# One gather in 56 replaced by row-by-row transfers from the sync and scalar queues in a GNN layer on one Trainium2 core

## The chip, the cores and the metric

The kernel runs on one core of one Trainium2 chip. The metric is device time in microseconds of one execution. Engines are named as in the profile: PE is TensorE, DVE is VectorE, ACT is ScalarE, POOL is GpSimd, SP is the sync engine; SPq, ACTq and DVEq are their sequencers.

## The reference

The input is a graph of 3125 nodes with 256 features each and 50,000 edges, sorted by destination. The kernel computes a GNN layer with a residual and then 30 steps of an FFN with a residual.

```python
def gnn(x, row, col, edge_weight, W_self, W_neigh, bias):       # x: layernorm of the nodes
    weighted = x[row] * edge_weight[:, None]
    num = segment_sum(weighted, col, num_segments=N)
    wsum = maximum(segment_sum(edge_weight, col, num_segments=N), 1e-8)
    out = x @ W_self.T + (num / wsum[:, None]) @ W_neigh.T + bias
    return out / maximum(norm(out, axis=-1, keepdims=True), 1e-12)

def ffn_step(h):                                                # 30 times
    h = h + 0.01 * tanh(h)
    h = h * sigmoid(h)
    h = layernorm(h, ln_w, ln_b)
    return einsum('bsc,dc->bsd', h, W) + b

x = x + gnn(layernorm(x), src, dst, edge_weight, ...)
x = x + ffn(layernorm(x))
```

## The kernel before

It has three stages. **Start:** x is loaded, normalized, and its rows are written to a scratch tensor in DRAM, `ln1_dram`, by seven transfers of SP (L334, semaphore `s_ln1w`). The edge lists are transposed so that edge k of a half group lies on partition k; `srcT` holds the source nodes as integers.

**Edge loop:** the edges are cut into 196 groups of 256, each group into two halves of 128 edges. A body of the loop takes 14 groups, so there are 14 bodies (`BODIES`) and 28 gathers in each. The tile `gath` has 28 slots (`RING`), one for each half group of a body.
- POOL gathers one slot after the other (L374): one indirect DMA fetches 128 rows of 1 KB from `ln1_dram` by 128 indices in `idx`, and raises the slot's own semaphore `s_g[r]`.
- `idx` is filled in seven segments of four slots (`SEG`). DVE copies the next body's segment into it after each second group (L707), which raises `s_idx`; as the copy stands behind the group's addition, it also tells that TensorE is done with the four slots. POOL waits for `s_idx` ahead of each segment.
- DVE makes for each group a one-hot tile that is scaled by the edge weights (L663). PE multiplies the gathered rows with it (L880, `window`): four products of 128 x 128 by 128 x 64 in f32. DVE adds the result into `numT` at a column that it reads from a table (L669). At the start of each body PE and DVE load 28 registers from that table (L683, L901). A group whose destinations span more than 64 nodes has further windows.
- Woven into each body are two tiles of x @ W_self.T: ACT copies a tile to `row_slot` (L468), PE transposes it after the third and the tenth group (L825, `self_transposes`), ACT copies the transposes to `lnT` (L470), PE multiplies two groups later (L894, `self_product`), and DVE adds the bias (L675).

**After the loop:** num @ W_neigh.T (L928), the norms, and the 30 FFN steps. SP has nothing to do in the edge loop and after it until it writes the results (L338).

The order of work on each engine is the order of its program; the only planning is by semaphores. All 28 slots are filled by the same queue, and a slot is filled for the next body as soon as its segment of `idx` is written.

Of the kernel before, what the change touches and what calls it, by code (L numbers as in the profile page):

```python
# [36 lines left out]
def gnn_ffn_kernel(nc, x, src, dst, edge_weight, w_self, w_neigh, gnn_bias, ln_w, ln_b, w_ffn, b_ffn, out):  # L37
    N, C = x.shape
# [6 lines left out]
    P = 112  # L45
    PJ = P // 4
    NT = -(-N // P)
    KC = C // 128
    GT = 4
    NG = NT // GT  # L50
# [6 lines left out]
    EG = 256  # L57
# [6 lines left out]
    RG = RING // 2  # L64
    SEG = 4
    SEGS = RING // SEG
    BODIES = GROUPS // RG
# [3 lines left out]
    ln1_dram = nc.dram_tensor("ln1_scratch", [NT * P, C], F32, kind="Internal").ap()  # L71

    with ExitStack() as ctx:
        def sb(name, shape, dt=F32):
            return ctx.enter_context(nc.sbuf_tensor(name, shape, dt))

        def sem(name):
            return ctx.enter_context(nc.semaphore(name))
# [5 lines left out]
        work = work_all[0:P, :, :]  # L84
        gath = sb("gath", [128, RING, C])
        row_slot = sb("row_slot", [P, 2, C])
        lnT = sb("lnT", [128, 2, KC, P])
# [24 lines left out]
        idx = sb("idx", [128, RING], I32)  # L112
        onehot = sb("onehot", [128, 2, 2, W])
        touch = sb("touch", [128, 1])
        touched = sb("touched", [128, 1])
        ident = sb("ident", [128, 128])
        ones_c = sb("ones_c", [128, 2, 32])
# [35 lines left out]
        psA = ps[:, 0:3, :]  # L153
# [24 lines left out]
        s_ln1v = sem("ln1_last_group_made")  # L178
        s_ln1w = sem("ln1_in_dram")
# [4 lines left out]
        s_row = sem("row_slot_filled")  # L184
        s_xT = sem("ln1_transposed")
        s_xTe = sem("ln1T_evicted")
        s_self = sem("self_product")
        s_selfe = sem("self_summed")
        s_idx = sem("indices_ready")
        s_g = [sem(f"gathered_{r}") for r in range(RING)]  # L190
        s_oh = sem("onehot_ready")
        s_go = sem("gathers_go")
        s_win = sem("window_product")
        s_num = sem("window_added")
        s_pad = sem("padding_made")
        s_xoh = sem("extra_onehot_ready")
        s_xwin = sem("extra_window_product")
# [46 lines left out]
        NA = 5  # L244
# [3 lines left out]
        def rows_of(g):  # L248
            return slice(g * GT, (g + 1) * GT)
# [42 lines left out]
            return stats[:, r, :].rearrange("p (b y) -> p b y", y=32)[:, :, row]  # L292

        RUNS = [(0, BODIES, 2)]
        TRANSPOSE_AT, PRODUCT_AT, SUM_AT = (2, 9), (4, 11), (5, 12)

        def load_edges(eng, table, tile, s):


            full = table[0:RQ * EG].rearrange("(r k) -> r k", k=EG)  # L300
            eng.dma_start(tile[0:RQ, 0, :], full).then_inc(s, 16)
            rest = table[RQ * EG:(GROUPS - 1) * EG].rearrange("(r k) -> r k", k=EG)
            eng.dma_start(tile[0:PA, 1, :], rest[0:PA, :]).then_inc(s, 16)
            eng.dma_start(tile[PA:RQ - 1, 1, :], rest[PA:RQ - 1, :]).then_inc(s, 16)
            tail = table[(GROUPS - 1) * EG:E].rearrange("(a k) -> a k", a=1)
            eng.dma_start(tile[RQ - 1:RQ, 1, 0:LAST], tail).then_inc(s, 16)
# [5 lines left out]
        @block.sync  # L312
        def _(sp):
            for g in range(NG):
                sp.dma_start(x_sb[0:PA, rows_of(g), :], row_blocks(x)[0:PA, rows_of(g), :]).then_inc(s_x[g], 16)
            load_edges(sp, dst, small_i, s_dst)
            fill_edges(sp, dst, small_i, s_dst)
            sp.wait_ge(s_dve, 1)
            load_edges(sp, edge_weight, rows_w, s_wts)
            for m, w in enumerate((w_self, w_neigh, w_ffn)):  # L320
                sp.dma_start(w_raw[:, m, :, :], w.rearrange("(k p) c -> p k c", p=128)).then_inc(s_par, 16)
            sp.dma_start(lnw_bc[:], ln_w.rearrange("(a c) -> a c", a=1).broadcast_to([128, C])).then_inc(s_par, 16)
            sp.dma_start(bias_bc[:], gnn_bias.rearrange("(a c) -> a c", a=1).broadcast_to([P, C])).then_inc(s_par, 16)
            sp.dma_start(bff_bc[:], b_ffn.rearrange("(a c) -> a c", a=1).broadcast_to([P, C])).then_inc(s_par, 16)
            sp.dma_start(lnb_col[:], ln_b.rearrange("(k p) -> p k", p=128), allow_slow_non_contiguous=True).then_inc(s_par, 16)
            sp.dma_start(bff_col[:], b_ffn.rearrange("(k p) -> p k", p=128), allow_slow_non_contiguous=True).then_inc(s_par, 16)

            ln1_out = ln1_dram.rearrange("(p t) c -> p t c", t=NT)
            for g in range(NG):
                if g < NA:  # L330
                    sp.wait_ge(s_ln1, (g + 1) * GT)
                else:
                    sp.wait_ge(s_ln1v, (g - NA + 1) * GT)
                sp.dma_start(ln1_out[:, rows_of(g), :], work[:, rows_of(g), :]).then_inc(s_ln1w, 16)  # L334

            for g in range(NG):
                sp.wait_ge(s_res, 2 * g + 2)
                sp.dma_start(row_blocks(out)[0:PA, rows_of(g), :], x_sb[0:PA, rows_of(g), :]).then_inc(s_out, 16)  # L338
                sp.dma_start(row_blocks(out)[PA:PB, rows_of(g), :], x_sb[PA:PB, rows_of(g), :]).then_inc(s_out, 16)
                if g == LASTG:  # L340
                    sp.dma_start(last_partition(out), x_sb[PB:P, 0:REST, :]).then_inc(s_out, 16)
            sp.wait_ge(s_out, 16 * (2 * NG + 1))
            sp.wait_ge(s_ln1w, 16 * NG)

        @block.gpsimd
        def _(pool):
# [11 lines left out]
            for g in range(NG):  # L358
                rows = rows_of(g)
# [5 lines left out]
                nc.gpsimd.tensor_scalar(shift[:, rows], sd[:, rows], -1.0, SHIFT, ALU.mult, ALU.add).then_inc(s_rec, 1)  # L365

            pool.wait_ge(s_ln1w, 16 * NG)
            with pool.Fori(0, BODIES) as i:
                for seg in range(SEGS):

                    pool.wait_ge(s_idx, i * SEGS + (seg + 1))
                    pool.sem_inc(s_go, 1)
                    for r in range(seg * SEG, (seg + 1) * SEG):
                        nc.gpsimd.indirect_dma_start(  # L374
                            out=gath[:, r, :], out_offset=None, in_=ln1_dram[:, :],
                            in_offset=bass.IndirectOffsetOnAxis(ap=idx[:, r:r + 1], axis=0)).then_inc(s_g[r], 16)


            def layer_step(g):
# [55 lines left out]
        def _(act):  # L435
# [25 lines left out]

            for first, end, tiles in RUNS[0:2]:
                act.wait_ge(s_ln1v, (NG - NA) * GT)
                with act.Fori(first, end) as i:
                    for u in range(tiles):
                        nc.scalar.copy(row_slot[:, u, :], work[:, bass.ds(i * 2 + u, 1), :].rearrange("p a c -> p (a c)")).then_inc(s_row, 1)  # L468
                        act.wait_ge(s_xT, i * 2 + (u + 1))
                        nc.scalar.copy(lnT[:, u, :, :], psA[:, u, 0:KC * P].rearrange("p (k n) -> p k n", k=KC)).then_inc(s_xTe, 1)  # L470


            def squares(g):
# [66 lines left out]
        def _(dve):  # L540
# [139 lines left out]
            make_onehot(onehot[:, 0, :, :], 0, None, s_oh)  # L680
            for first, end, tiles in RUNS:
                with dve.Fori(first, end) as i:
# [140 lines left out]
        def _(pe):  # L823
# [48 lines left out]
            entry = [pe.alloc_register(f"tensor_entry_{n}") for n in range(2 * RG)]  # L872
            pe.reg_mov(extra, 0)

            def window(j, s):

                for c in range(KC):
                    for h in range(2):
                        rows = gath[:, 2 * j + h, c * 128:(c + 1) * 128]
                        mm = nc.tensor.matmul(psB[:, j % 2, c * W:(c + 1) * W], rows, onehot[:, j % 2, h, :],  # L880
                                              start=(h == 0), stop=(h == 1))
                mm.then_inc(s, 1)
# [13 lines left out]
                mm.then_inc(s_self, 1)  # L896

            pe.wait_ge(s_num, 1)
            for first, end, tiles in RUNS:
                with pe.Fori(first, end) as i:  # L900
                    pe.load(entry, tab[0:1, bass.ds(i * RG, RG), :].rearrange("a g b -> a (g b)"))  # L901
                    for j in range(RG):
                        g = i * RG + j
                        for h in range(2):
                            pe.wait_ge(s_g[2 * j + h], i * 16 + 16)
                        pe.wait_ge(s_oh, g * 2 + 2)
                        window(j, s_win)
                        count = pe.snap(entry[2 * j + 1], min_val=1, max_val=SPAN // W)
                        with pe.If(count > 1):
                            with pe.Fori(1, count) as k:  # L910
                                pe.wait_ge(s_xoh, pe.snap(extra, min_val=0, max_val=GROUPS * SPAN // W) * 2 + 2)
                                window(j, s_xwin)
                                pe.reg_add(extra, extra, 1)
                        if j in TRANSPOSE_AT[0:tiles]:
                            self_transposes(i * 2 + TRANSPOSE_AT.index(j), TRANSPOSE_AT.index(j))
                        if j in PRODUCT_AT[0:tiles]:
                            self_product(i * 2 + PRODUCT_AT.index(j), PRODUCT_AT.index(j))


# [127 lines left out]
```

## Time and profile before

| | us |
|---|---|
| median of 3 runs | 1390.27 (1390.03 to 1390.48) |
| the profiled execution | 1389.26 |
| its span, first to last instruction | 1387.4 |
| POOL busy over the span | 1150.7 (83%) |
| PE busy over the span | 1201.6 (87%) |
| DVE busy over the span | 1009.2 (73%) |
| ACT busy over the span | 774.3 (56%) |

The shares are averages over stages of different kinds: the edge loop lies between about 31 and 527 us of the span, the FFN behind it. Times in the rows are microseconds from the start of the span; "idle before" is how long the engine had sat when the instruction began, and the name behind the arrow is what ended that. "issue" there means that nothing the profile shows was waited for.

### The profile page before, as it was taken

Reading aid. Unit: us, or ns where it says so; the run is one execution under the profiler, and the core shown is the slowest. Engines: PE = TensorE matmul, PEld = TensorE weight load, DVE = VectorE, ACT = ScalarE, POOL = GpSimd, SP = SyncE. Lnnn points to the kernel's source line nnn. Section 1 sums busy time; section 2 is a strip of 40 time slices with the busy share of each in tenths; the row PEclk is TensorE's granted clock in tenths of the full one; section 3 lists DMA queues with packets and bytes.
Section 4 is the critical chain, followed back from the end, with each engine's and each line's share of the span. In section 5 each row is a group of like instructions: output and inputs, shape, how many; then the busy total and the mean of one; then the engine's idle time right before and its main releaser. Section 6 shows DMA issues by size and latency. Waiting matters only on the chain.

```text
span 1387.4 us, 33310 instructions
## 1 busy us (share of the span) xinstructions
PE 1201.6 (87%) x10912; PEld 865.6 (62%) x10913; DVE 1009.2 (73%) x1937; ACT 774.3 (56%) x1533; POOL 1150.7 (83%) x1336
## 2 busy tenths in 40 slices
PE   0788787878788787589999999999999999999997
PEld 0777776777777677455555555555555555555556
DVE  8443333333333336789999999999999999999986
ACT  4100000000000003879989989989999999999982
POOL 4777777777777773599999999999999999999996
PEclk9655555555555559799999999999999999999999
DMA  8333333333333330000000000000000000000003
GB/s 242 105 107 107 104 106 107 104 106 107 105 106 107 104 106 12 1 2 2 0 0 0 0 0 0 0 0 0 0 0 0 0 0 0 0 0 0 0 1 94
DMA packets 24244, 63.64 MB, mean 46 GB/s; under 512 B 7561, under 2 KB 9268, under 8 KB 24150
## 3 DMA queue, kind: packets, MB, share of 16 engines
q0 software_dynamic: 18816, 51.41, 12.9%
q1 hardware_dynamic: 4894, 10.72, 2.6%
q10 hardware_dynamic: 442, 0.65, 0.2%
q14 instruction: 78, 0.64, 0.2%
q8 instruction: 14, 0.23, 0.1%
HBM read 56.33 MB, written 6.41 MB: 45 GB/s over the span
## 4 chain that ended last, share of the span: by engine, by line
PE 48%; POOL 25%; issue 14%; ACT 5%; DVE 4%; DMA 1%; DVEq 1%; POOLq 1%; ACTq 0%
PE ps L953 26%; POOL gath L374 19%; PE ps L825 8%; PE ps L994 7%; PE ps L880 5%; ACT numT L505 4%; POOL rstep L414 3%; PE ps L894 1%; PE ps L969 1%; DMA x_sb<-in_x_dram 1%; DVE y_sb L723 1%; POOL vstep L411 1%; DVE x_sb L730 1%; POOL vstep L409 1%; DMA gath<-ln_scratch,idx 1%
## 5 line engine op out<-in xcount | busy, mean ns | idle before, releaser
L374 POOL DMA_INDIRECT gath<-ln_scratch,idx x392 | 371.9, 949 | 125.9 <-issue 120.1
L880 PE MATMUL ps<-onehot,gath 128*128 128x64 f32 x1568 | 338.3, 401 | 94.6 <-DVE onehot L663 64.0
L880 PEld LDWEIGHTS ps<-onehot,gath 128*128 128x128 f32 x1568 | 329.0, 313 | 114.2 <-DVE onehot L663 76.5
L419 POOL TENSOR_TENSOR gath<-work,iota_f 128x896 f16<-128x896 f32 x210 | 398.3, 1897 | 0.7 <-DVE iota_f L793 0.7
L953 PE MATMUL ps<-iota_f,w 128*128 128x448 f16 x1624 | 374.3, 353 | 0.0
L495 ACT ACTIVATE gath<-ps,bcol 128x448 f32<-128x448 f32 x406 | 254.8, 628 | 78.2 <-PE ps L953 77.9
L470 ACT COPY lnT<-ps 128x224 f32<-128x224 f32 x28 | 9.7, 346 | 455.8 <-PE ps L825 455.8
L505 ACT ACTIVATE numT<-gath,bcol 128x448 f32<-128x448 f32 x406 | 246.7, 657 | 0.0
L953 PEld LDWEIGHTS ps<-iota_f,w 128*128 128x128 f16 x1624 | 159.1, 98 | 114.0 <-issue 0.7
L782 DVE TENSOR_TENSOR work<-numT,ps 128x896 f32<-128x896 f32 x210 | 225.0, 1072 | 6.1 <-PE ps L825 6.1
L414 POOL TENSOR_TENSOR rstep<-vstep,mhalf 128x4 f32<-128x4 f32 x210 | 212.3, 1011 | 17.5 <-POOL vstep L411 2.2
L793 DVE TENSOR_TENSOR iota_f<-numT,ps 128x896 f16<-128x896 f32 x210 | 225.3, 1073 | 0.0
L763 DVE TENSOR_TENSOR gath<-ps,gath 128x896 f32<-128x896 f32 x210 | 221.1, 1053 | 2.8 <-ACT gath L495 2.8
L953 PE MATMUL ps<-gath,w 128*128 128x448 f16 x812 | 220.1, 353 | 0.0
L669 DVE TENSOR_TENSOR numT<-numT,ps 128x128 f32 x196 | 56.4, 288 | 179.5 <-PE ps L880 179.3
L663 DVE TENSOR_SCALAR onehot<-iota_f,dstT,wT 128x64 f32<-128x64 f32 x394 | 107.9, 332 | 91.1 <-issue 81.5
L825 PE MATMUL ps<-ident,rstep 128*128 128x128 f32 x840 | 137.4, 286 | 28.8 <-POOL rstep L414 28.8
L825 PEld LDWEIGHTS ps<-ident,rstep 128*128 128x128 f32 x840 | 86.7, 137 | 68.1 <-POOL rstep L414 37.0
L953 PEld LDWEIGHTS ps<-gath,w 128*128 128x128 f16 x812 | 79.6, 98 | 74.4 <-issue 0.4
L994 PE MATMUL ps<-numT,ones_c 128*32 128x112 f32 x2640 | 98.4, 267 | 7.4 <-ACT gath L516 3.8
L994 PE MATMUL ps<-gath,ones_c 128*32 128x112 f32 x2520 | 100.6, 262 | 1.1 <-ACT gath L518 0.7
L778 DVE STREAM_TRANSPOSE stats<-ps 128x128 f32<-128x128 f32 x210 | 65.4, 312 | 48.8 <-PE ps L994 43.5
(124 smaller groups left out, 1098.7 us busy)
## 6 DMA issues: line engine op xcount, KB each, us to landing
gath<-ln_scratch,idx POOLq DMA_INDIRECT x392, 2.7
ln_scratch<-work SPq DMA_DIRECT2D x7, 448.0 KB, 6.3
x_sb<-in_x_dram SPq DMA_DIRECT2D x7, 384.0 KB, 7.8
out_dram<-x_sb SPq DMA_DIRECT2D x7, 384.0 KB
x_sb<-in_x_dram ACTq DMA_DIRECT2D x7, 60.0 KB, 8.0
out_dram<-x_sb SPq DMA_DIRECT2D x7, 60.0 KB
w_raw<-in_L_gnn_W_self_dram SPq DMA_DIRECT2D x1, 256.0 KB, 11.5
w_raw<-in_L_gnn_W_neigh_dram SPq DMA_DIRECT2D x1, 256.0 KB, 11.7
```

Source lines behind the costliest of these rows:

```text
L374: nc.gpsimd.indirect_dma_start(out=gath[:, r, :], out_offset=None, in_=ln1_dram[:, :], in_offset=bass.IndirectOffsetOnAxis(ap=idx[:, r:r + ...
L414: nc.gpsimd.tensor_tensor(rstep[:, r, :], vstep[:, r, :], mhalf[:, :], ALU.pow).then_inc(s_rs, 1)
L419: nc.gpsimd.tensor_tensor(loT[:, g, :, :], hnT[:, g, :, :], hiT[:, g, :, :], ALU.subtract).then_inc(s_lo, 1)
L495: nc.scalar.activation(uT[:, i % 2, c, :], psZ[:, (i % 2) * KC + c, 0:B], ACT.Tanh, bias=zero_col[:, 0:1] if first else bcol[:, c:c + 1], ...
L505: nc.scalar.activation(sT[:, (i - 1) % NG, c, :], uT[:, (i - 1) % 2, c, :], ACT.Silu, bias=zero_col[:, 0:1] if first else bcol[:, c:c + 1] ...
L763: nc.vector.tensor_tensor(uT[:, i % 2, :, :], psZ[:, (i % 2) * KC:(i % 2 + 1) * KC, 0:B], uT[:, i % 2, :, :], ALU.add).then_inc(s_u, 1)
L782: nc.vector.tensor_tensor(strips(hnT[:, g, :, :]), strips(sT[:, g, :, :]), factors(r), ALU.mult).then_inc(s_hn, 1)
L793: nc.vector.tensor_tensor(strips(hiT[:, g, :, :]), strips(sT[:, g, :, :]), factors(r), ALU.mult).then_inc(s_hi, 1)
L825: return nc.tensor.transpose(o, i, ident[0:n, 0:n])
L880: mm = nc.tensor.matmul(psB[:, j % 2, c * W:(c + 1) * W], rows, onehot[:, j % 2, h, :], start=(h == 0), stop=(h == 1))
L953: mm = nc.tensor.matmul(psZ[:, (i % 2) * KC + d, 0:B], w16[:, wp, c, d * 128:(d + 1) * 128], (loT if part else hiT)[:, g, c, :], start=(n ...
L994: mm = nc.tensor.matmul(o, ones_c[:, row, :], nodes[:, j, :, :], start=(n == 0), stop=(n == len(parts) - 1), tile_position=(0, 32 * j))
```

## The change

One of the 56 slots of two bodies, slot 13 of the second one, is no longer gathered by POOL. Its 128 rows are fetched one at a time into a tile of its own, `direct`. A row's source node is loaded from the edge list in DRAM into a register, and the transfer of 1 KB takes its address from that register. SP fetches 92 of the rows, with four loads of 23 registers. ACT fetches 36, in two blocks of 18 with one load each, behind the two `lnT` copies of the first body of a pair. Each of the two waits once per pair (ACT once per block) for the `s_idx` value at which the segment with slot 13 is written for the first body of the pair, which tells that PE is done with the old rows in `direct`. PE waits for both counts of rows in the second body, and takes the rows from `direct` there. The loops of POOL, ACT and PE are unrolled to two bodies and run 7 times; DVE's loop stays as it is.

```diff
+        direct = sb("direct", [128, C])
+        s_rows_sp = sem("direct_rows_of_sync_landed")
+        s_rows_act = sem("direct_rows_of_act_landed")
...
+        R_DIRECT = 13
+        SP_ROWS = 92
+        ACT_ROWS = 18
+        def fetch_rows(eng, regs, pair_no, first, end, signal):
+
+            for a in range(first, end, len(regs)):
+                part = regs[0:min(len(regs), end - a)]
+                at = (pair_no * (2 * RG) + RG + R_DIRECT // 2) * EG + (R_DIRECT % 2) * 128 + a
+                eng.load(part, src[bass.ds(at, len(part))].rearrange("(a k) -> a k", a=1))
+                if a == first:
+                    eng.wait_ge(s_idx, pair_no * (2 * SEGS) + (R_DIRECT // SEG + 1))
+                for k, reg in enumerate(part):
+                    node = eng.snap(reg, min_val=0, max_val=N - 1)
+                    eng.dma_start(direct[a + k:a + k + 1, :], ln1_dram[bass.ds(node, 1), :]).then_inc(signal, 16)
...
+            sp.wait_ge(s_ln1w, 16 * NG)
+            regs = [sp.alloc_register(f"sync_row_{n}") for n in range(23)]
+            with sp.Fori(0, BODIES // 2) as it:
+                fetch_rows(sp, regs, it, 0, SP_ROWS, s_rows_sp)
...
-            with pool.Fori(0, BODIES) as i:
-                for seg in range(SEGS):
+            with pool.Fori(0, BODIES // 2) as it:
+                for half in range(2):
+                    for seg in range(SEGS):
...
+                            if half == 0 or r != R_DIRECT:
...
+            regs = [act.alloc_register(f"act_row_{n}") for n in range(ACT_ROWS)]
+            act.wait_ge(s_ln1v, (NG - NA) * GT)
+            act.wait_ge(s_ln1w, 16 * NG)
+            with act.Fori(0, BODIES // 2) as it:
+                for u in range(4):
...
+                    if u < 2:
+                        fetch_rows(act, regs, it, SP_ROWS + u * ACT_ROWS, SP_ROWS + (u + 1) * ACT_ROWS, s_rows_act)
...
+                        if half and 2 * j + h == R_DIRECT:
+                            rows = direct[:, c * 128:(c + 1) * 128]
...
+                            if 2 * j + h == R_DIRECT and half:
+                                pe.wait_ge(s_rows_sp, it * (16 * SP_ROWS) + 16 * SP_ROWS)
+                                pe.wait_ge(s_rows_act, it * (32 * ACT_ROWS) + 32 * ACT_ROWS)
```

## Rows read from the trace of the kernel before

**Rows 1.** The source view of L374: durations in ns, first and last start; landing.
```profile
L374 POOL DMA_INDIRECT gath<-ln_scratch,idx x392: 942/949/1211, 31.2 to 521.4; - x196
...
DMA to landing us min/median/max: 2.6/2.7/4.0
```

**Rows 2.** Timeline of POOL: start, duration, what, idle before; first and last gathers.
```profile
31.17 1.21 POOL L374 DMA_INDIRECT gath<-ln_scratch,idx  x1 [6.68 <-issue]
...
521.35 0.95 POOL L374 DMA_INDIRECT gath<-ln_scratch,idx  x1 [0.30 <-issue]
```

**Rows 3.** Waits from 60 to 520 us: total us, times, longest.
```profile
POOL gath L374 <- issue: 106.1, 348, 0.3
...
PE ps L880 <- DMA gath<-ln_scratch,idx: 23.5, 26, 2.0
...
POOL gath L374 <- DVE idx L707: 5.8, 19, 0.3
```

**Rows 4.** Timeline of DVE: the first one-hot after each stop between bodies.
```profile
79.49 0.54 DVE L663 TENSOR_SCALAR onehot<-iota_f,dstT,wT 128x64 f32<-128x64 f32 x2 [5.69 <-issue]
...
113.38 0.54 DVE L663 TENSOR_SCALAR onehot<-iota_f,dstT,wT 128x64 f32<-128x64 f32 x2 [5.76 <-issue]
...
147.06 0.56 DVE L663 TENSOR_SCALAR onehot<-iota_f,dstT,wT 128x64 f32<-128x64 f32 x2 [5.43 <-issue]
181.44 0.54 DVE L663 TENSOR_SCALAR onehot<-iota_f,dstT,wT 128x64 f32<-128x64 f32 x2 [5.57 <-issue]
216.60 0.54 DVE L663 TENSOR_SCALAR onehot<-iota_f,dstT,wT 128x64 f32<-128x64 f32 x2 [5.70 <-issue]
...
498.08 0.54 DVE L663 TENSOR_SCALAR onehot<-iota_f,dstT,wT 128x64 f32<-128x64 f32 x2 [5.46 <-issue]
```

**Rows 5.** Source view of L683: the loads of 28 registers, ns.
```profile
L683 DVEq TENSOR_LOAD <-tab x14: 1848/1852/2110, 43.8 to 496.0; - x14
```

**Rows 6.** Timeline of DVE: the loop's last addition.
```profile
526.29 0.28 DVE L669 TENSOR_TENSOR numT<-numT,ps 128x128 f32 x1
```

**Rows 7.** Timeline of SP: L304 is one row of 1 KB, L306 0.3 KB.
```profile
5.02 0.28 SPq L304 DMA_DIRECT2D small_i<-in_dst_dram  x1
5.35 0.25 SPq L306 DMA_DIRECT2D small_i<-in_dst_dram  x1
5.64 0.25 SPq L310 DMA_DIRECT2D small_i<-in_dst_dram  x1
...
7.76 0.53 SPq L321 DMA_DIRECT2D w_raw<-in_L_gnn_W_neigh_dram  x1
8.33 3.22 SPq L321 DMA_DIRECT2D w_raw<-in_L_ffn_W_dram  x1
...
13.80 2.88 SPq L326 DMA_DIRECT2D bff_col<-in_L_ffn_b_dram  x1
```

**Rows 8.** Source views of L468 and L707: register operations ahead of dynamic addresses, ns.
```profile
L468 ACTq FUSED_REGOPS  x14: 52/52/58, 51.8 to 502.8; - x14
...
L707 DVEq FUSED_REGOPS  x98: 72/72/76, 50.3 to 526.8; - x98
```

**Rows 9.** Timelines of DVE and PE in the second body: sixth addition, index copy, transposes, last addition.
```profile
91.11 0.29 DVE L669 TENSOR_TENSOR numT<-numT,ps 128x128 f32 x1 [2.37 <-PE ps L880]
...
95.62 0.17 DVE L707 COPY idx<-srcT 128x4 int32 x1 [0.43 <-issue]
...
98.15 0.58 PE L825 MATMUL ps<-ident,row_slot 112*128 112x112 f32 x2
...
106.79 0.28 DVE L669 TENSOR_TENSOR numT<-numT,ps 128x128 f32 x1
```

**Rows 10.** Timeline of ACT in the same body.
```profile
84.17 0.35 ACT L470 COPY lnT<-ps 128x224 f32<-128x224 f32 x1 [18.25 <-PE ps L825]
84.41 0.41 ACT L468 COPY row_slot<-work 112x256 f32 x1
98.77 0.35 ACT L470 COPY lnT<-ps 128x224 f32<-128x224 f32 x1 [13.95 <-PE ps L825]
...
118.06 0.35 ACT L470 COPY lnT<-ps 128x224 f32<-128x224 f32 x1 [18.56 <-PE ps L825]
```

**Rows 11.** Windows: PE, PEld, DVE, ACT, POOL busy, then clock, DMA share, GB/s; the gathers' queue.
```profile
95.00:130.00 35.00, 28.12 (x131) 26.59 (x130) 14.32 (x55) 1.39 (x4) 26.48 (x28) 0.55 0.37 106
...
q0 software_dynamic: 18816, 51.41, 12.9%
```

More of the change, by code:

```diff
@@ L367, in _ @@
             pool.wait_ge(s_ln1w, 16 * NG)
-            with pool.Fori(0, BODIES) as i:
-                for seg in range(SEGS):
[L371 to L376, printed above, removed]
+            with pool.Fori(0, BODIES // 2) as it:
+                for half in range(2):
+                    for seg in range(SEGS):
+                        pool.wait_ge(s_idx, it * (2 * SEGS) + (half * SEGS + seg + 1))
+                        pool.sem_inc(s_go, 1)
+                        for r in range(seg * SEG, (seg + 1) * SEG):
+                            if half == 0 or r != R_DIRECT:
+                                nc.gpsimd.indirect_dma_start(
+                                    out=gath[:, r, :], out_offset=None, in_=ln1_dram[:, :],
+                                    in_offset=bass.IndirectOffsetOnAxis(ap=idx[:, r:r + 1], axis=0)).then_inc(s_g[r], 16)
             def layer_step(g):
@@ L460, in _ @@
             nc.scalar.activation(touched[:], touch[:], ACT.Silu)
[L464 to L470, printed above, removed]
+            regs = [act.alloc_register(f"act_row_{n}") for n in range(ACT_ROWS)]
[3 more added lines that the diff above has]
+                for u in range(4):
+                    nc.scalar.copy(row_slot[:, u % 2, :], work[:, bass.ds(it * 4 + u, 1), :].rearrange("p a c -> p (a c)")).then_inc(s_row, 1)
+                    act.wait_ge(s_xT, it * 4 + (u + 1))
+                    nc.scalar.copy(lnT[:, u % 2, :, :], psA[:, u % 2, 0:KC * P].rearrange("p (k n) -> p k n", k=KC)).then_inc(s_xTe, 1)
+                    if u < 2:
+                        fetch_rows(act, regs, it, SP_ROWS + u * ACT_ROWS, SP_ROWS + (u + 1) * ACT_ROWS, s_rows_act)
             def squares(g):
@@ L873, in _, with window @@
             pe.reg_mov(extra, 0)
-            def window(j, s):
+            def window(half, j, s):
                 for c in range(KC):
                     for h in range(2):
-                        rows = gath[:, 2 * j + h, c * 128:(c + 1) * 128]
+                        if half and 2 * j + h == R_DIRECT:
+                            rows = direct[:, c * 128:(c + 1) * 128]
+                        else:
+                            rows = gath[:, 2 * j + h, c * 128:(c + 1) * 128]
                         mm = nc.tensor.matmul(psB[:, j % 2, c * W:(c + 1) * W], rows, onehot[:, j % 2, h, :],
@@ L898, in _ @@
             pe.wait_ge(s_num, 1)
-            for first, end, tiles in RUNS:
-                with pe.Fori(first, end) as i:
+            with pe.Fori(0, BODIES // 2) as it:
+                for half in range(2):
+                    i = it * 2 + half
                     pe.load(entry, tab[0:1, bass.ds(i * RG, RG), :].rearrange("a g b -> a (g b)"))
@@ L904, in _ @@
                         for h in range(2):
-                            pe.wait_ge(s_g[2 * j + h], i * 16 + 16)
+                            if 2 * j + h == R_DIRECT and half:
+                                pe.wait_ge(s_rows_sp, it * (16 * SP_ROWS) + 16 * SP_ROWS)
+                                pe.wait_ge(s_rows_act, it * (32 * ACT_ROWS) + 32 * ACT_ROWS)
+                            elif 2 * j + h == R_DIRECT:
+                                pe.wait_ge(s_g[2 * j + h], it * 16 + 16)
+                            else:
+                                pe.wait_ge(s_g[2 * j + h], i * 16 + 16)
                         pe.wait_ge(s_oh, g * 2 + 2)
-                        window(j, s_win)
+                        window(half, j, s_win)
                         count = pe.snap(entry[2 * j + 1], min_val=1, max_val=SPAN // W)
@@ L911, in _ @@
                                 pe.wait_ge(s_xoh, pe.snap(extra, min_val=0, max_val=GROUPS * SPAN // W) * 2 + 2)
-                                window(j, s_xwin)
+                                window(half, j, s_xwin)
                                 pe.reg_add(extra, extra, 1)
-                        if j in TRANSPOSE_AT[0:tiles]:
+                        if j in TRANSPOSE_AT:
                             self_transposes(i * 2 + TRANSPOSE_AT.index(j), TRANSPOSE_AT.index(j))
-                        if j in PRODUCT_AT[0:tiles]:
+                        if j in PRODUCT_AT:
                             self_product(i * 2 + PRODUCT_AT.index(j), PRODUCT_AT.index(j))
```

## The prediction

> **What bounds the kernel now.** I read the page first for the shape of the span: the edge loop, in which POOL gathers rows and TensorE multiplies them with one-hot tiles, fills about 31 to 527 us, and the FFN that follows uses neither gathers nor SP. So I read the loop alone. The gathers come first [rows 1, 2]. There are 392 of them, the first starts at 31.17 us and the last at 521.35, so one is started every (521.35 - 31.17) / 391 = 1.2537 us: 0.95 us busy and 0.30 us between two of them. The reader should look at the idle time: in the whole loop POOL never sat longer than 0.3 us before a gather, so no index was ever late for it [rows 3]. The 5.8 us that this view puts down to VectorE's index copies are the same 0.3 us gaps.
>
> TensorE and VectorE run a chain of their own: one-hot, product, addition, and at the end of each body a stop of 5.7 us on VectorE, of which 1.85 us is the load of 28 registers [rows 4, 5]. The starts after these stops give the pace of a body: 33.89 and 33.68 us in the first bodies, where TensorE has rows in store, then 35.16 us at 216.60, where it has caught up with POOL (28 x 1.2537 = 35.1). TensorE also waits 23.5 us in all for landings of gathers [rows 3]. The last addition ends at 526.57 us, 5.2 us after the last gather's start [rows 2, 6]. So POOL sets the end of the loop, and the other chain is only a little faster. How little matters here: 79.49 + 12 x 33.8 = 485.1 us would be the start of body 14 without POOL, against 498.08, and it lasts 526.57 - 498.08 = 28.5 us, so that chain alone would end at 513.6 us.
>
> **What the change does, and its price.** *Removed:* one gather in 56, seven in all. 7 x 1.2537 = 8.8 us off POOL. Its loop ends at 526.57 - 8.8 = 517.8 us; TensorE's own chain, at 513.6, leaves 4.2 us in hand. The whole 8.8 us therefore comes off, as long as the new work delays TensorE by no more than 4.2 us in sum.
>
> *Added on SP:* per pair of bodies 92 one-row DMAs and four loads of 23 indices. SP did nothing in this loop, so its own time is free until the rows are late. A one-row issue of 1 KB takes 0.28 us and the next begins 0.33 us after it; the shortest step here is 0.29 us (0.3 KB), the longest of a plain transfer 0.57 us (7.76 to 8.33, 256 KB) [rows 7]. I leave out the issues of 2.9 and 3.2 us, as those stand behind hundreds of row pieces still queued and a single row brings one. No row of this trace has an issue with its address in a register. Its arithmetic is nearest to the FUSED_REGOPS rows, 0.052 and 0.072 us [rows 8]. I take 0.33 + 0.07 = 0.40 us per row, being a 1 KB row like these; the bounds are 0.29 and 0.57 + 0.07 = 0.64. For a load of 23 registers I take the 1.85 us of the 28-register load [rows 5], which reads SBUF where the new one reads DRAM; it is the nearest row. So SP needs 92 x 0.40 + 4 x 1.85 = 44.2 us a pair, between 34.1 and 66.3.
>
> *When that is too long, first pair.* SP can start when the scratch is written, which is when POOL's first gather starts, 31.2 us. TensorE wants the rows at the seventh window of the second body, at about 91.1 us [rows 9]. Landing taken as a gather's 2.7 us [rows 1], the time allowed is 91.1 - 31.2 - 2.7 = 57.2 us, plus the 4.2 us in hand: 61.4. 44.2 fits, the upper bound does not.
>
> *Later pairs.* This is a closed loop. SP may overwrite the tile only once the index copy two windows later is made, so a cycle is: rows issued, 2.7 us landing, then from 91.1 to 95.8 us (4.7 us) the two windows and the copy [rows 9], then the next rows. The jump back and the first load (5.7 us by VectorE's stop) lie beside these 7.4 us. The cycle is 92 x r + 3 x 1.85 + 7.4: 49.8 us at r = 0.40, 71.8 us at r = 0.64. POOL's new pair takes 55 x 1.2537 = 68.9 us. SP becomes the bound at r = (68.9 - 13.0) / 92 = 0.61 us.
>
> The Trainium skill ("Runtime: NRT & Kernel Launch", Instruction fetch mechanics) says that a sequencer's register load from HBM takes about 200 ns a register, even in bulk. The trace shows 1.85 / 28 = 0.066 us a register, from SBUF [rows 5]. By the page a load of 23 is 4.6 us (estimate), SP's pair is 36.8 + 18.4 = 55.2 us, still inside, and r may only rise to 0.52 us before SP is the bound.
>
> *Added on ACT:* 36 rows in two blocks of 18, each after a copy of a transposed tile, in the even bodies. Behind a block waits the next row_slot copy, and TensorE waits for that. In this trace ACT is free from 84.52 us until TensorE's next transposes at 98.15, less the copy's 0.41: 13.2 us; the second block has about 18 us (99.12 to 118.06, less 0.58 of transposes and 0.41 of copy) [rows 10, 9]. A block costs 1.85 + 18 x 0.40 = 9.1 us, at the upper bound 13.4, so even that is only 0.15 us late, seven times 1.1 us in all, inside the 4.2. Nothing else runs on ACT here. ACT's rows are issued by the start of the body that uses them, six windows ahead of their use.
>
> *Added on TensorE:* one more wait in every second body and a loop unrolled to two bodies. VectorE's loop, which carries the longer stop between bodies, is unchanged, so I count nothing either way; a wait more is one register operation of 0.07 us, 0.5 us over the loop, inside the 4.2. The two-body loop on POOL is hidden too: its steps between bodies are no longer than those inside.
>
> *Transfers:* 896 rows of 1 KB beside 51.4 MB of gathers. The 16 engines are busy 0.37 of the time in the loop [rows 11], so I count nothing.
>
> **Sum.** 1389.26 (the profiled execution) - 8.8 = 1380.5 us. The runs' median lies 1.0 us above that execution, so 1381.5 us for the median.
>
> **Rivals.**
> - *SP becomes the bound (slower).* One mechanism: the price r of a register-addressed row, in the closed loop above. It decides at r = 0.61 us. At 0.64 the first rows land at 31.2 + 66.3 + 2.7 = 100.2 us, six cycles of 71.8 follow, and 16.0 us from that window to its body's last addition (91.1 to 107.07 [rows 9]): 547.0 us against 526.6, so 1389.26 + 20.4 + 1.0 = 1410.7 us. For it: the slope is steep (each 0.01 us on r is 6.4 us) and neither the price nor a load from DRAM has a row. Against it: every one-row issue in the trace is far below. Chance 0.21.
>   By the skill's 200 ns a register (same page and section), r = 0.64 would give a first landing at 111.2 us and cycles of 80.1 us, so 607.8 at the end of the loop: 1471.5 us. That is outside my range, and I give it little of the 0.21.
> - *TensorE's chain takes over part-way.* Late first rows (SP at 62 to 66 us a pair, or loads that are slow once) or a late copy behind ACT's block use up the 4.2 us and more. Each us over it costs one. At half the gain lost the time is 1385.9 us. For it: only 4.2 us are in hand. Against it: by rows SP has 13 us to spare. Chance 0.10.
> - *The gathers themselves get longer beside the rows.* POOL stays the bound, and 8.8 / 385 = 0.023 us on each gather, 2.4% of 0.949, takes the gain away: 1390.3 us, the change has no effect. For it: gather beside other traffic is something this trace hardly shows. Against it: 390 gathers at one pace whatever VectorE did, and engines busy 0.37. Chance 0.07.
> - *Forecast:* everything hidden, 1380.3 to 1382.5 us. Chance 0.62.
>
> **How the numbers follow.** Apart by less than 0.2% (2.8 us) this kernel's runs can't be told from no change. Faster: the forecast and nearly all of the second rival, 0.71. Same: 0.06, most of it the third. Slower: the first and the rest of the third, 0.23. The range runs from 1380 us (no more than seven gathers can be saved) to 1411 us, the upper bound of the row price; what is left out is mostly the far part of the SP rival, some 0.12, and a little below. The forecast's own range is 1380.3 to 1382.5.
>
> **What the profile after would show.** Right: 385 gathers at 1.254 us, the last about 512.6 us; TensorE's waits for `direct` near nothing, and SP idle between pairs; all that follows the loop is 8.8 us earlier and unchanged in length. Wrong: row issues on SP at 0.61 us or more and register loads well over 1.85 us; TensorE waiting for SP's rows in each odd body with POOL waiting for index copies; ACT's blocks over 13 us with TensorE waiting for row_slot; gathers longer than 0.95 us. What would break the forecast is the one price that I carried over from other instructions, that of a row addressed from a register.

## Result and the profile after

| | before | after |
|---|---|---|
| median of 5 runs | 1390.32 us (1390.03 to 1390.50) | 1461.04 us (1460.03 to 1462.29) |
| span of the profiled execution | 1387.4 us | 1459.2 us |

The ratio is 1.0508, 95% interval 1.0495 to 1.0521: slower by 70.7 us, where 8.8 us less was forecast. The measured time lies outside the range of 1380 to 1411.

The loop's last addition ends 70.4 us later than in [rows 6], at 596.97 us; what follows the loop is 1.4 us longer. So nearly all of it is in the edge loop. From the page of the changed kernel: the shares of the chain that ended last, by engine and by line, and the group of the gathers (busy us, mean ns, idle us before and its releaser):

```profile
PE 42%; SPq 29%; issue 12%; POOL 6%; ACT 5%; DVE 3%; DMA 2%; ACTq 0%; POOLq 0%; DVEq 0%
PE ps L991 25%; SPq L308 16%; SPq L313 11%; PE ps L853 7%; PE ps L1032 7%; ACT numT L533 4%; POOL rstep L439 3%; PE ps L911 2%; SPq L312 2%; PE ps L1007 1%; DMA x_sb<-in_x_dram 1%; DVE y_sb L751 1%; DVE x_sb L758 1%; POOL vstep L436 1%; DMA direct<-ln_scratch 1%
...
L399 POOL DMA_INDIRECT gath<-ln_scratch,idx x385 | 364.8, 947 | 173.1 <-issue 116.2
```

SP's sequencer holds 29% of the chain. L308 is the register load in `fetch_rows`, L313 the row transfer, L911 the window's product (L880 before), L697 its addition (L669) and L735 the index copy (L707). Each of the 385 gathers takes no longer than before (mean 947 ns, [rows 1] median 949), but POOL idles more: it waits for index copies, and those stand behind TensorE, which waits for `direct`. The waits of 60 to 590 us (total us, times, longest), to be read against [rows 3], and one of POOL's own stops in its timeline:

```profile
PE ps L911 <- DMA direct<-ln_scratch: 86.3, 7, 18.0
...
POOL gath L399 <- DVE idx L735: 56.6, 24, 9.3
```
```profile
508.38 0.94 POOL L399 DMA_INDIRECT gath<-ln_scratch,idx  x1 [9.13 <-DVE idx L735]
```

TensorE waits seven times, once in each pair. VectorE's timeline gives the length of a cycle, from one addition of slot 13's group to the next:

```profile
504.96 0.29 DVE L697 TENSOR_TENSOR numT<-numT,ps 128x128 f32 x1 [11.54 <-PE ps L911]
...
583.12 0.29 DVE L697 TENSOR_TENSOR numT<-numT,ps 128x128 f32 x1 [11.19 <-PE ps L911]
```

That is 78.2 us, where POOL needs 68.9. What SP does in it: the source view of the loads (ns, minimum/median/maximum) and of the transfers:

```profile
L308 SPq TENSOR_LOAD <-in_src_dram_ptr x28: 1002/1112/1501, 30.2 to 559.1; - x28
...
L308 SPq TENSOR_LOAD <-in_src_dram x28: 3321/9732/10583, 31.7 to 560.5; - x28
...
L308 ACTq TENSOR_LOAD <-in_src_dram x14: 2833/5259/8621, 55.3 to 545.4; - x14
```
```profile
L313 SPq MOVE direct<-ln_scratch x644: 29/29/38, 35.5 to 579.4; - x161
L313 SPq DMA_DIRECT2D direct<-ln_scratch x644: 224/225/315, 35.5 to 579.4; - x161
```

A row's issue is 0.225 us and the step from row to row 0.415 (in the chain below the last transfer begins 0.83 us, two steps, after the one at 116.66). The loads are the surprise: most take 9.7 us, and a load of 1.1 us for the tensor's address goes ahead of each. The view mixes short and long loads, which is why its minimum lies so far below its median. The chain in order of time shows the short first load of the pair (31.66), a load of the address (45.56) and the three long ones, and then the loop that the forecast described: last row issued, 1.44 us landing, two windows, index copy, next row.

```profile
31.66 3.59 SPq L308
...
45.56 1.11 SPq L308
...
46.86 10.51 SPq L308
...
68.27 10.58 SPq L308
...
90.24 9.91 SPq L308
...
109.10 0.23 SPq L313
...
109.51 1.44 DMA direct<-ln_scratch
...
111.18 3.69 PE ps L911 x16
...
115.83 0.18 DVE idx L735
...
116.20 0.27 SPq L313
...
116.66 0.23 SPq L313
...
117.08 0.23 SPq L313
...
117.49 0.23 SPq L313
```

In the 42 loads in order of time (28 of SP, 14 of ACT) the pattern has no exception: the first load of a pair on SP takes 3.3 to 3.8 us, the other three 9.6 to 10.6; on ACT the first takes 2.8 to 3.1, the second 7.4 to 8.6. What sets the first ones apart was the question for the experiments. A half group's 128 indices begin at a multiple of 512 bytes. Within them SP's loads begin at index 0, 23, 46 and 69, that is at byte 0, 92, 184 and 276, and ACT's at byte 368 and 440. Only 0 and 368 are multiples of 16.

### The profile page after: what moved, and what is told of

It reads as the page before. It is cut to its first block, busy times and chain, and to the rows that moved or that the text cites. A ratio compares the mean times of both kernels' runs of the same rounds, so it can differ in the third digit from the quotient of the medians.

```text
span 1459.2 us, 36167 instructions
## 1 busy us (share of the span) xinstructions
PE 1194.0 (82%) x10912; PEld 859.9 (59%) x10913; DVE 1007.9 (69%) x1937; ACT 775.0 (53%) x1533; POOL 1143.3 (78%) x1329
## 4 chain that ended last, share of the span: by engine, by line
PE 42%; SPq 29%; issue 12%; POOL 6%; ACT 5%; DVE 3%; DMA 2%; ACTq 0%; POOLq 0%; DVEq 0%
PE ps L991 25%; SPq L308 16%; SPq L313 11%; PE ps L853 7%; PE ps L1032 7%; ACT numT L533 4%; POOL rstep L439 3%; PE ps L911 2%; SPq L312 2%; PE ps L1007 1%; DMA x_sb<-in_x_dram 1%; DVE y_sb L751 1%; DVE x_sb L758 1%; POOL vstep L436 1%; DMA direct<-ln_scratch 1%
## 5 line engine op out<-in xcount | busy, mean ns | idle before, releaser
L399 POOL DMA_INDIRECT gath<-ln_scratch,idx x385 | 364.8, 947 | 173.1 <-issue 116.2
L911 PE MATMUL ps<-onehot,gath 128*128 128x64 f32 x1540 | 322.8, 393 | 175.6 <-DMA direct<-ln_scratch 86.3
L911 PEld LDWEIGHTS ps<-onehot,gath 128*128 128x128 f32 x1540 | 316.4, 307 | 190.5 <-DVE onehot L691 94.1
L697 DVE TENSOR_TENSOR numT<-numT,ps 128x128 f32 x196 | 56.3, 287 | 250.0 <-PE ps L911 249.5
L494 ACT COPY row_slot<-work 112x256 f32 x28 | 11.3, 404 | 195.5 <-issue 154.7
```

Of the source, the lines that this page charges most:

```text
L399: nc.gpsimd.indirect_dma_start(out=gath[:, r, :], out_offset=None, in_=ln1_dram[:, :], in_offset=bass.IndirectOffsetOnAxis(ap=idx[:, r:r + ...
```

## Experiments

Time is given as the median, and as the ratio to the kernel before on the same chip with its 95% interval.

**1. Indices from SBUF.** Seven small transfers at the start copy the 896 indices to one partition, `near`; the loads read there, with the same blocks of 23 and 18.

```diff
...
+            for p in range(BODIES // 2):
+                first = (p * (2 * RG) + RG + R_DIRECT // 2) * EG + (R_DIRECT % 2) * 128
+                sp.dma_start(near[0:1, p * 128:(p + 1) * 128],
+                             src[first:first + 128].rearrange("(a k) -> a k", a=1)).then_inc(s_near, 16)
...
-                eng.load(part, src[bass.ds(at, len(part))].rearrange("(a k) -> a k", a=1))
+                eng.load(part, near[0:1, bass.ds(pair_no * 128 + a, len(part))])
```

> The changed kernel, but the 896 row indices are brought once into one SBUF partition at the start, and both SP and ACT load their registers from there. Theory L (the register loads from DRAM are the whole loss: 28 on SP at 10.9 us each): a load falls to about 1.5 us, SP's pair to 92 x 0.415 + 4 x 1.5 = 44 us, the cycle is set by POOL again, and the time is 1381.5 us (1380.5 to 1383). Rival C (the rows themselves, through one tile that SP may only refill after its use, set the cycle): the loop stays at 78 us a pair and the time near 1461 us. Rival U (part of the loss is the unrolled loops or traffic beside the gathers): it lands between, 1390 us or more.

Measured: 1382.74 us, ratio 0.9946 (0.9932 to 0.9959). Theory L holds in what it blames: the loads were the loss, and neither the rows nor the unrolled loops. The size that it gave a load does not hold. The source view, ns:

```profile
L309 SPq TENSOR_LOAD <-near x28: 1994/4841/4880, 31.3 to 476.4; - x28
...
L309 ACTq TENSOR_LOAD <-near x14: 1637/2872/4088, 52.4 to 474.2; - x14
```

4.84 us, not 1.5, for the same three of four; here too the first of a pair is short, 2.0 us. The pair costs 38.2 + 2.0 + 3 x 4.84 = 54.7 us and fits. SP now waits for the index copy in each pair after the first, 66.7 us over six pairs, so SP no longer sets the pace:

```profile
SPq L313 <- DVE idx L742: 66.7, 6, 12.8
```

**2. Loads alone.** The kernel before with nothing but register loads on SP.

```diff
+            with sp.Fori(0, 48) as it:
+                for many in (23, 12, 6, 1):
+                    sp.load(regs[0:many], src[bass.ds(it * 1024 + 128, many)].rearrange("(a k) -> a k", a=1))
```

> The kernel before, with nothing of the change but register loads: SP loads 23, 12, 6 and 1 registers from the edge list in DRAM, 48 times over, from the start of the edge loop into the FFN stage; no rows are fetched. Theory L1 (a load from DRAM costs one round trip per register, and the gathers' traffic makes each trip long): in the edge loop 23 registers take about 10 us and 1 about 0.4, in proportion; behind the loop, where nothing is transferred, the same load takes 3 to 3.6 us as the very first one in the changed kernel did. Rival L2 (the row transfers of SP and ACT make them long): here they take 3 to 4 us all along. Rival L3 (a fixed price per load): 1 register costs nearly as much as 23. Time as before, 1390.3 us, within 1 us, unless the loads themselves disturb the gathers.

Measured: 1390.87 us, ratio 1.0000 (0.9991 to 1.0009). Inconclusive: the trace shows SP's 48 rounds, but no load in them, and no register that they would have filled was read. It stands as a near repeat of the kernel before, which differs only by an empty loop on SP. Experiment 6 asks the same question with each load used.

**3. Only SP from SBUF.** As 1, but ACT's 14 loads stay with DRAM.

```diff
+                if signal is s_rows_sp:
+                    eng.load(part, near[0:1, bass.ds(pair_no * 128 + a, len(part))])
+                else:
+                    eng.load(part, src[bass.ds(at, len(part))].rearrange("(a k) -> a k", a=1))
```

> As the kernel with indices in SBUF, but only SP loads from SBUF; ACT keeps its 14 loads of 18 registers from DRAM. Theory L says that SP's loads were what counted. ACT's first block of a pair then still takes about 1 + 5 to 8 + 18 x 0.41 = 14 to 17 us against 13.2 us free, so 1 to 4 us per pair on TensorE's chain, 7 to 28 us in all less the 4.2 in hand: 1384 to 1400 us. If ACT's blocks were harmless: 1381.5 us.

Measured: 1384.62 us, ratio 0.9954 (0.9940 to 0.9967), which can't be told from experiment 1, though it lies at the lower end of what was expected if ACT's blocks cost something. The trace decides that they don't. ACT's timeline shows its blocks ending ahead of TensorE's need: the `lnT` copies still wait after the `row_slot` copy, and the transposes never waited for `row_slot` in the loop (source view of L863).

```profile
64.29 0.40 ACT L504 COPY row_slot<-work 112x256 f32 x1 [11.41 <-issue]
65.87 0.35 ACT L506 COPY lnT<-ps 128x224 f32<-128x224 f32 x1 [1.17 <-PE ps L863]
75.17 7.17 ACTq L318 DMA_DIRECT2D direct<-ln_scratch  x18
82.47 0.40 ACT L504 COPY row_slot<-work 112x256 f32 x1 [16.25 <-issue]
84.85 0.35 ACT L506 COPY lnT<-ps 128x224 f32<-128x224 f32 x1 [1.98 <-PE ps L863]
```

The slow kind of load falls into the longer gap, so ACT's slow loads are hidden. The loss was SP's. The loop's last addition ends at 519.35 us in this profile against 517.38 in experiment 1. POOL accounts for 1.1 us of that (its last gather starts at 513.66 against 512.53); what the rest is stays open.

**4. The unrolled loops alone.** All 56 slots gathered, no rows fetched, loops of two bodies.

```diff
-                fetch_rows(sp, regs, it, 0, SP_ROWS, s_rows_sp)
...
-                            if half == 0 or r != R_DIRECT:
+                            if True:
...
```

> The changed kernel's loops (POOL, ACT and TensorE unrolled to two bodies), but all 56 slots gathered by POOL and no rows fetched. Forecast and theory L: as before, 1390.3 us within 1 us. Rival U: the unrolling costs or brings more than 2 us.

Measured: 1390.68 us, ratio 0.9999 (0.9990 to 1.0008). The unrolling costs nothing.

**5. The same kernel, its loads cut at multiples of 16 bytes.** Everything from DRAM as in the change, the same rows on the same engines. SP's loads now begin at byte 0, 96, 192 and 288, ACT's at 368 and 432.

```diff
+        ACT_FROM = (92, 108, 128)
...
-            regs = [sp.alloc_register(f"sync_row_{n}") for n in range(23)]
+            regs = [sp.alloc_register(f"sync_row_{n}") for n in range(24)]
...
-            regs = [act.alloc_register(f"act_row_{n}") for n in range(ACT_ROWS)]
+            regs = [act.alloc_register(f"act_row_{n}") for n in range(20)]
...
-                        fetch_rows(act, regs, it, SP_ROWS + u * ACT_ROWS, SP_ROWS + (u + 1) * ACT_ROWS, s_rows_act)
+                        fetch_rows(act, regs, it, ACT_FROM[u], ACT_FROM[u + 1], s_rows_act)
```

> The changed kernel with one thing different: how its 128 rows are cut into register loads. SP loads 24, 24, 24, 20 instead of 4 x 23, ACT 16 and 20 instead of 2 x 18, so that each load begins at a multiple of 16 bytes; the indices still come from DRAM, each engine fetches as many rows as before. In the changed kernel each engine's first load of a pair (at a multiple of 16 bytes) took about 3.4 us on SP and 2.9 on ACT, the others (at 92, 184 and 276 bytes; at 440) 9.6 to 10.6 and 7.4 to 8.6. Theory A (the address decides: at a multiple of 16 bytes the registers come four at a time): all of SP's loads take 3.4 us, its pair 38.2 + 4 x 4.5 = 56 us, the cycle falls to POOL's 68.9 and the time to about 1383 us (1381 to 1385). Rival P (the place in the pair decides: the second and later loads are slow since they stand behind a train of row transfers): the loads stay at 10 us, the time at 1461 us. Rival D (DRAM is slow whatever the address): 1461 us too.

Measured: 1384.51 us, ratio 0.9949 (0.9935 to 0.9962). With loads of 24, 24, 24 and 20 instead of four of 23, the ratio falls from 1.0508 to 0.9949 (from 1461.0 to 1384.5 us). The source view:

```profile
L309 SPq TENSOR_LOAD <-in_src_dram x28: 2162/2730/3248, 31.6 to 479.3; - x28
...
L309 ACTq TENSOR_LOAD <-in_src_dram x14: 1727/2097/2633, 55.5 to 478.0; - x14
```

No load is slow any more, not even those that stand right behind a train of 24 rows, so rival P falls, and rival D too. The 23-register load at byte 0 took 3.4 us, the 24-register one takes 2.7: one register more, and less time. That fits reads of four registers at once from 16 aligned bytes, and single reads for what is left: 24 are 6 reads, 23 are 5 and 3.

This run also shows how little TensorE's own chain had in hand. The source view of L912, the window's product, has no wait for a gather or for `direct` in the whole loop, so nothing but that chain set its pace:

```profile
its engine sat idle before it (us, times) until:
  DVE onehot L692: 171.3, 78
  issue: 6.1, 2
```
```profile
109.65 0.28 DVE L698 TENSOR_TENSOR numT<-numT,ps 128x128 f32 x1
...
519.38 0.29 DVE L698 TENSOR_TENSOR numT<-numT,ps 128x128 f32 x1 [0.34 <-PE ps L912]
```

From the second body's last addition to the fourteenth's that is 34.14 us a body, where the forecast took 33.8. The loop ends at 519.67 us, 1.9 later than the 517.8 of the forecast, though POOL's last gather starts at 512.14, ahead of the 512.6 of the forecast: here TensorE's chain ends the loop and not POOL. It was 2.9 us behind the profile of before at the second body's end (106.79 there, [rows 9]). The repeat of the kernel before in experiment 2 stands at 109.82 at that place, so this late start isn't the change's, but with no gather to wait for nothing makes up for it.

**6. A table of loads.** The kernel before, with 14 rounds of loads on SP, each followed by one row transfer that uses its last register.

```diff
+            tests = ((0, 23), (1, 23), (2, 23), (0, 24), (0, 12), (1, 12), (0, 1))
+            with sp.Fori(0, 14) as it:
+                for place in range(2):
+                    for n, (off, many) in enumerate(tests):
+                        if place:
+                            sp.load(regs[0:many], near[0:1, bass.ds(it * 64 + off, many)])
+                        else:
+                            sp.load(regs[0:many], src[bass.ds(it * 128 + off, many)].rearrange("(a k) -> a k", a=1))
+                        node = sp.snap(regs[many - 1], min_val=0, max_val=N - 1)
+                        at = place * len(tests) + n
+                        if at == 0:
+                            sp.wait_ge(s_spare, it * (32 * len(tests)) + 16)
+                        sp.dma_start(spare[at:at + 1, :], ln1_dram[bass.ds(node, 1), :]).then_inc(s_spare, 16)
```

> The kernel before, plus one thing on SP: 14 rounds of seven register loads from the edge list in DRAM and the same seven from an SBUF copy of it, each followed by a single row transfer whose address is the load's last register. No train of transfers stands ahead of a load. Loads: 23 registers at 0, 4 and 8 bytes beyond a 256-byte boundary, 24 at 0, 12 at 0 and at 4 bytes, 1 at 0. Theory A with the durations so far (one read per register, but one read for four that lie in 16 aligned bytes; a read is 0.43 us from DRAM and 0.21 to 0.26 from SBUF): from DRAM 8, 23, 23, 6, 3, 12 and 1 reads, so 3.4, 9.8, 9.8, 2.7, 1.3, 5.1 and 0.4 us; from SBUF 2.0, 4.8, 4.8, 1.6, 0.8, 2.6 and 0.3. Rival P (the train of rows ahead slows a load): the loads at 4 and 8 bytes are as fast as those at 0. Theory L1 (the gathers' traffic lengthens each read from DRAM): the rounds behind the edge loop are clearly shorter than those within. Time as before within 1.5 us.

Measured: 1391.11 us, ratio 1.0003 (0.9991 to 1.0015). The source view of the DRAM loads, each in its own stretch, in the order of the list (23 registers at 0, 4 and 8 bytes, 24 at 0, 12 at 0 and 4, 1 at 0), for the round at 101 to 144 us; then those from SBUF in the same round; then the first three from DRAM in the round at 564 us, behind the edge loop. The rounds begin at multiples of 256 bytes:

```profile
L350 SPq TENSOR_LOAD <-in_src_dram x1: 3355/3355/3355, 101.3 to 101.3; - x1
...
L350 SPq TENSOR_LOAD <-in_src_dram x1: 9398/9398/9398, 106.7 to 106.7; - x1
...
L350 SPq TENSOR_LOAD <-in_src_dram x1: 9392/9392/9392, 118.0 to 118.0; - x1
...
L350 SPq TENSOR_LOAD <-in_src_dram x1: 2577/2577/2577, 129.2 to 129.2; - x1
...
L350 SPq TENSOR_LOAD <-in_src_dram x1: 1424/1424/1424, 133.4 to 133.4; - x1
...
L350 SPq TENSOR_LOAD <-in_src_dram x1: 4890/4890/4890, 136.7 to 136.7; - x1
...
L350 SPq TENSOR_LOAD <-in_src_dram x1: 492/492/492, 143.6 to 143.6; - x1
...
L348 SPq TENSOR_LOAD <-near x1: 1992/1992/1992, 144.7 to 144.7; - x1
...
L348 SPq TENSOR_LOAD <-near x1: 4842/4842/4842, 147.3 to 147.3; - x1
...
L348 SPq TENSOR_LOAD <-near x1: 4833/4833/4833, 152.7 to 152.7; - x1
...
L348 SPq TENSOR_LOAD <-near x1: 1697/1697/1697, 158.0 to 158.0; - x1
...
L348 SPq TENSOR_LOAD <-near x1: 984/984/984, 160.1 to 160.1; - x1
...
L348 SPq TENSOR_LOAD <-near x1: 2707/2707/2707, 161.6 to 161.6; - x1
...
L348 SPq TENSOR_LOAD <-near x1: 512/512/512, 164.8 to 164.8; - x1
...
L350 SPq TENSOR_LOAD <-in_src_dram x1: 3305/3305/3305, 564.5 to 564.5; - x1
...
L350 SPq TENSOR_LOAD <-in_src_dram x1: 8945/8945/8945, 569.6 to 569.6; - x1
...
L350 SPq TENSOR_LOAD <-in_src_dram x1: 9007/9007/9007, 580.5 to 580.5; - x1
```

Each of the 14 loads lies within 0.5 us of theory A's number. Four bytes off the 16-byte grid make the same load 2.8 times as long from DRAM and 2.4 times from SBUF, with no train of rows ahead, so rival P falls here too. 8 bytes off is as bad as 4. It is the load's first address that decides: 12 registers from 4 bytes on hold two whole blocks of 16 bytes, and still took 4.9 us, the time of 12 single reads; with those two blocks read at once it would have been 6 reads and some 2.6 us (estimate from 2.577 us for 6). Theory L1, the gathers' traffic, has only a small part: over all rounds the load at 4 bytes has a median of 9.63 us within the loop and 8.94 behind it, 8% more beside the gathers. The loads don't disturb the gathers, as the time stays.

**7. Both remedies,** indices in SBUF and the blocks of experiment 5.

```diff
+        ACT_FROM = (92, 108, 128)
...
+                eng.load(part, near[0:1, bass.ds(pair_no * 128 + a, len(part))])
...
+            regs = [sp.alloc_register(f"sync_row_{n}") for n in range(24)]
```

> Both remedies: indices in SBUF and every load at a multiple of 16 bytes. Theory A: SP's loads take 2.0 us all four, ACT's 1.5 to 2.0, and nothing is gained on the kernel with indices in SBUF alone, as POOL set the pace there already, unless ACT's later blocks held TensorE a little: 1382 us, within 1.5 us of that kernel.

Measured: 1381.90 us, ratio 0.9939 (0.9926 to 0.9951), the lowest median of all. The source view has SP's loads at 1.59 us and ACT's at 1.33:

```profile
L310 SPq TENSOR_LOAD <-near x28: 1357/1586/1630, 31.7 to 471.6; - x28
```

Its interval overlaps those of experiments 1 and 5, so only that all three are faster than the kernel before, by 6 to 9 us in the medians, is shown, not an order among them.

## Why the prediction was wrong, step by step

- *The size of SP's loads: the step that failed.* "For a load of 23 registers I take the 1.85 us of the 28-register load [rows 5], which reads SBUF where the new one reads DRAM; it is the nearest row." The three slow loads of a pair cost 9.7 us and the first 3.4, each with 1.1 us for the tensor's address: about 37 us a pair where 7.4 stood. Two things were different from the row. DRAM makes a read some 0.41 to 0.43 us where SBUF has 0.21 to 0.28 (23 registers off the grid and 24 on it in experiment 6, divided by their 23 and 6 reads). The address makes it 23 reads instead of 8: [rows 5] loads 28 registers at multiples of 112 bytes, 7 x 16, so by the same rule that row is seven reads of 0.26 us. I took the row's duration without asking how its address lay. Either of the two alone stayed hidden (experiments 1 and 5). The prediction closes by calling the price of a row "the one price that I carried over from other instructions"; the load was a second such price, and the one that failed.
- *No upper end for it.* The range took an upper bound for the price of a row's issue and none for the load, though I wrote that a load from DRAM has no row. With the steep slope behind it this was the term that needed one: break-even is at (68.9 - 38.2 - 6.7) / 3 = 8.0 us for a load with its address, with the cycle's measured terms, and for the first pair at (91.1 - 31.2 - 1.4 - 38.2) / 4 = 5.1 us; measured were 10.8 and, on the mean of the first pair's four, 9.8.
- *The price of a row's issue: right.* 0.40 us was taken, 0.415 measured. The rival had the right place and the wrong term: SP did become the bound, and not by a row of 0.61 us.
- *The closed loop: right.* With measured terms a cycle is 38.2 us for 92 rows, three slow loads with their addresses of about 11 us, and 6.7 us from the last row's issue to the next pair's first (109.51 to 116.20): 78 us, measured 78.2. Four loads and 92 rows put the first pair's last row at 109.5 us. From there 6 x 78.2 and some 17.4 us for landing and the rest of a body give 596 us for the loop's end, measured 597.0.
- *The Trainium skill's figure* ("Runtime: NRT & Kernel Launch", Instruction fetch mechanics: about 200 ns a register for loads from HBM, even in bulk): it stood beside the sum and pointed the right way. The traces don't agree with it as it stands: a load from DRAM took 0.41 to 0.42 us a register off the 16-byte grid, twice the figure, and 0.11 on it, half of it. The load from SBUF off the grid has that size (4.84 / 23 = 0.210 us), the one on it 0.07. By the figure alone SP would still have fitted (55.2 us a pair). Only a row price of 0.64 with it gave 1471.5, which is near the result by chance, as the row price was 0.415.
- *The 8.8 us: right once the loads are short.* In experiment 1 the last addition ends at 517.38 us and in 7 at 517.57, where 517.8 was forecast. The medians are 8.5 and 8.7 us below the kernel before on the same chip. With loads from DRAM, in 3 and 5, it ends at 519.35 and 519.67, and the medians are 6.6 and 6.1 us below.
- *The 4.2 us in hand on TensorE's chain: wrong, without effect on the sign.* The pace of 33.8 us came from the first two differences of [rows 4]; the third, 181.44 - 147.06, is 34.4 with next to no wait for gathers. Experiment 5 has 34.14 over twelve bodies. From 106.79 us ([rows 9]) that is 516.8 us for the chain's end and not 513.6, so about 1 us in hand. To move a second gather of a pair in the same way would win little more (an estimate; no run shows it).
- *The unrolling and the gathers' length: right.* Experiment 4, and the 947 ns of a gather.
- *ACT's blocks: harmless as forecast, by luck.* Its loads were as badly sized as SP's. The first pair's blocks took 12.0 and 17.3 us in the changed kernel (lnT copy's end at 54.28 and 67.90 to the last issue's end at 66.29 and 85.20), where 9.1 stood and 13.4 was the upper bound. They stayed hidden as the fast load falls into the gap of 13.2 us and the slow one into that of 18.
- *What is behind the loop* was 1.4 us longer than in the profile of before, and 1.7 to 2.9 us in the profiles of the experiments, in experiment 2 too (1.9 us), whose program differs from the kernel before only by an empty loop on SP. TensorE's granted clock was 1.00 (2.4 GHz) right behind the loop in the profile of before, and 0.62 on the mean there in experiment 2; but in the changed kernel it was 1.00 as well. Where these 1 to 3 us come from stays open; as experiment 2 shows them without the change, it need not be the change's.

## What to carry to other kernels

A register load took the time of a row of reads: four values at a time when the load begins at a multiple of 16 bytes, with single reads for a rest below four, and one value at a time when it begins beside that grid (tried at 4, 8 and 12 bytes beside it). So cut such loads in multiples of four from a 16-byte boundary, and keep the table in SBUF. When the nearest row of a trace differs in memory, address or size from what is priced, that difference needs its own bound, and the steepest slope of the sum says which bound matters first. Work that is hidden in a closed loop has a cliff: here 8.8 us to win, against 7 us lost for each us that a pair takes too long.

## What the runs showed of the hardware that was not expected

- Register loads from DRAM: 23 registers took 9.4 us at 4 bytes off the 16-byte grid and 3.4 on it, 24 on it 2.6, and one 0.49. From SBUF the same four took 4.8, 2.0, 1.7 and 0.51. A load from DRAM at a computed address has another of 1.0 to 1.5 us ahead of it.
- A one-row transfer with its address in a register keeps SP for 0.225 us, and one can follow each 0.415 us; the last row's 1 KB landed 1.44 us after its issue began.
- 896 such transfers beside 385 gathers left a gather at 0.947 us on the mean.
